# Attention and routed experts on eight cores: coarser weight gathers, earlier list and z gathers, first biases chosen on VectorE

**Profile.** The page is one execution under the profiler, slowest core; times in us unless marked ns, Lnnn a source line. Parts: engine busy times, 40 slices in busy tenths (PEclk is TensorE's granted clock), DMA queues, the critical chain, the costliest instruction groups (busy, mean ns, idle before and its releaser), DMA issues.

```text
span 1660.8 us, 26630 instructions; the slowest of 8 cores (1533.9 to 1660.8 us)
## 1 busy us (share of the span) xinstructions
PE 1284.0 (77%) x8163; PEld 649.2 (39%) x8163; DVE 573.1 (35%) x1316; ACT 602.0 (36%) x1600; POOL 407.5 (25%) x400
## 2 busy tenths in 40 slices
PE   0959898889989799217888889888887888888920
PEld 0313332223323233104555556555554555555610
DVE  3365765674445444601111112112111111112128
ACT  0225665656678576402122122112221222112317
POOL 2000000000000000142444443544344444444100
PEclk9979999899989899658898899998898989989975
DMA  9820112131364618449862999792882963492497
GB/s 182 136 52 14 52 56 81 45 77 52 44 112 44 108 49 107 176 80 186 176 118 46 167 217 174 136 177 40 147 153 44 194 115 49 97 196 39 114 277 293
DMA packets 66052, 191.94 MB, mean 116 GB/s; under 512 B 25440, under 2 KB 27984, under 8 KB 56528
## 3 DMA queue, kind: packets, MB, share of 16 engines
q0 software_dynamic: 47136, 125.14, 43.4%
q1 hardware_dynamic: 18784, 65.10, 12.8%
HBM read 462.74 MB, written 55.24 MB: 312 GB/s over the span
## 4 chain that ended last, share of the span: by engine, by line
PE 64%; issue 8%; DMA 8%; DVE 6%; another core or an unknown queue 5%; DVEq 4%; ACT 4%; SPq 0%; ACTq 0%; POOL 0%; POOLq 0%
PE pb L759 22%; PE pb L772 19%; PE pb L577 6%; PE pb L633 4%; PE pb L660 4%; PE pb L586 3%; DMA x1d<-xt 2%; PE pb L596 2%; PE pb L665 2%; ACT hT L895 2%; DVEq L914 2%; DMA zd<-zt 2%; DMA xr<-x 1%; DMA rwf<-rw 1%
## 5 line engine op out<-in xcount | busy, mean ns | idle before, releaser
L895 ACT ACTIVATE hT<-pb,b1s 128x256 bf16<-128x256 f32 x368 | 172.5, 474 | 647.1 <-PE pb L759 546.5
L818 ACT ACTIVATE slab<-pb 128x512 bf16<-128x512 f32 (+3 forms) x896 | 315.6, 471 | 202.3 <-PE pb L633 187.2
L759 PE MATMUL pb<-zTa,W1a 128*128 128x256 bf16 x1536 | 197.4, 289 | 78.7 <-ACT hT L895 58.3
L759 PE MATMUL pb<-zTb,W1b 128*128 128x256 bf16 x1408 | 186.5, 296 | 59.0 <-ACT hT L895 38.8
L759 PEld LDWEIGHTS pb<-zTa,W1a 128*128 128x128 bf16 x1536 | 148.5, 103 | 128.0 <-issue 93.9
L759 PEld LDWEIGHTS pb<-zTb,W1b 128*128 128x128 bf16 x1408 | 139.7, 105 | 106.4 <-issue 72.1
L772 PE MATMUL pb<-W2a,hT 128*128 128x512 bf16 x768 | 167.7, 379 | 0.0
L660 PE MATMUL pb<-slab,VS 128*64 128x512 bf16 (+3 forms) x640 | 126.6, 380 | 36.5 <-DVE slab L1076 34.2
L772 PE MATMUL pb<-W2b,hT 128*128 128x512 bf16 x704 | 153.7, 379 | 0.0
L459 POOL DMA_INDIRECT tab<-dat,posi x24 | 24.3, 1014 | 517.0 <-DVE posi L1001 513.8
L665 PE MATMUL pb<-slab,FS 128*64 128x512 bf16 (+3 forms) x640 | 119.4, 361 | 0.0
(11 more groups left out here) (228 smaller groups left out, 1437.6 us busy)
## 6 DMA issues: line engine op xcount, KB each, us to landing
x1f<-x1d SPq DMA_DIRECT2D x4, 2048.0 KB, 26.6
accf<-accd SPq DMA_DIRECT2D x8, 1024.0 KB, 13.0
y<-accf SPq DMA_DIRECT2D x16, 512.0 KB, 2.6
xt<-x SPq DMA_DIRECT2D x14, 512.0 KB, 4.3
x1d<-xt SPq DMA_DIRECT2D x14, 512.0 KB
xr<-x SPq DMA_DIRECT2D x13, 512.0 KB, 4.0
accd<-at SPq DMA_DIRECT2D x12, 512.0 KB
W2a<-w POOLq DMA_DIRECT2D x4, 1024.0 KB
```

Of the source, the lines that this page charges most:

```text
L759: r = e.matmul(PB[4 + fc % 2][:, 0:256], W1s[h][:, w0:w0 + 128], zT[h][:, cc * 256:(cc + 1) * 256], start=(cc == 0), stop=(cc == 7))
L818: r = e.activation(slab[it % 4][:, hp * 512 + a0:hp * 512 + a1], PB[2 * (it % 2) + hp][:, a0:a1], AF.Exp, bias=float(bias), scale=0.125)
L895: e.activation(hT[:, fc * 256:(fc + 1) * 256], PB[4 + fc % 2][:, 0:256], AF.Gelu, bias=b1s[p % 3][:, fc:fc + 1], scale=1.0).then_inc(s_ge, 1)
```

**Starting point.**

| what | value |
|---|---|
| median of 3 runs | 1657.93 us (1652.67 to 1669.98) |
| the profiled execution's own time | 1662.59 us |
| its span on the slowest core (core 1) | 1660.8 us |
| spans of cores 0 to 3 | 1614.5, 1660.8, 1578.0, 1641.4 us |
| spans of cores 4 to 7 | 1547.2, 1542.3, 1533.9, 1554.5 us |
| PE, PEld, DVE, ACT, POOL busy | 77, 39, 35, 36, 25% |
| DMA packets, MB, under 512 B | 66052, 191.94, 25440 |
| queue of GpSimd's DMAs (q0) | 47136 packets, 125.14 MB, 43.4% of 16 engines |

**Computes.**

```python
# x: (8, 2048, 1024)
x = x + _layernorm(_L0_attn_ref(_layernorm(x, axis=-1), Wq, Wk, Wv, Wo), axis=-1)   # 16 heads, causal
x = x + _layernorm(_L0_ffn_ref(_layernorm(x, axis=-1), ...), axis=-1)

def _L0_ffn_ref(x, ln_g, ln_b, rW, rb, W1, b1, W2, b2):       # E = 8 experts, top 2, hidden 2048
    z = _layernorm(x, ln_g, ln_b)
    probs = jax.nn.softmax(jnp.einsum('bth,he->bte', z, rW) + rb, axis=-1)
    topv, topi = jax.lax.top_k(probs, 2)
    mask = jnp.sum(jax.nn.one_hot(topi, E) * topv[..., None], axis=-2)
    w = mask / jnp.maximum(jnp.sum(mask, axis=-1, keepdims=True), 1e-08)
    hid = jax.nn.gelu(jnp.einsum('bth,ehf->btef', z, W1) + b1, approximate=False)
    outs = jnp.einsum('btef,efh->bteh', hid, W2) + b2
    return x + jnp.sum(outs * w[..., None], axis=2)
```

**Change tried.** Weight matrices are laid out and gathered in two halves each instead of four quarters; a half waits for the 8 column blocks that use its buffer. Each place has a list of its own in one tile, gathered four places ahead instead of three (four before the first place), and z goes three places ahead into four buffers instead of two into three. In a place's order of issues the scatter of the place before now comes ahead of everything but the list, the z gathers stand between the two weight matrices, and the list no longer waits for the scale of three places before. The gather of the first biases is gone: a table of all experts' is loaded at the start, place 0 takes its columns, and VectorE forms the columns of all places once by a one-hot product and a sum.

```diff
-    w1_in = din("w1", [E * 4 * 128, 4096], F32)
-    w2_in = din("w2", [E * 4 * 128, 4096], F32)
-    b1_in = din("b1h", [E * 128, 16], F32)
+    w1_in = din("w1", [E * 2 * 128, 8192], F32)
+    w2_in = din("w2", [E * 2 * 128, 8192], F32)
+    b1_in = din("b1h", [128, E * 16], F32)
...
+        b1a = vt("b1a", [128, 128], F32, CB + 2816)
...
         zg = [vt("zg%d" % i, [128, 2048], BF16, (164 + 4 * i) * KB) for i in range(3)]
+        zg.append(vt("zg3", [128, 2048], BF16, 192 * KB))
         zT = [vt("zTa", [128, 2048], BF16, 176 * KB), vt("zTb", [128, 2048], BF16, 180 * KB)]
-        b1s = [vt("b1s%d" % i, [128, 16], F32, 186 * KB + 64 * i) for i in range(3)]
-        lst = [vt("lst%d" % i, [128, 4], F32, 187 * KB + 32 * i) for i in range(6)]
-        toki = [vt("toki%d" % i, [128, 2], I32, 188 * KB + 32 * i) for i in range(6)]
-        idx = vt("idx", [128, 7 * NPL], I32, 189 * KB)
+        b1p = vt("b1p", [128, 16 * NPL], F32, 186 * KB)
+        lst = vt("lst", [128, 4 * NPL], F32, 187 * KB + 512)
+        toki = vt("toki", [128, 2 * NPL], I32, 188 * KB)
+        oneh = vt("oneh", [128, 8 * NPL], F32, 188 * KB + 256)
+        b1t = vt("b1t", [128, 12 * 128], F32, 196 * KB)
+        idx = vt("idx", [128, 6 * NPL], I32, 189 * KB)
         fst = vt("fst", [128, 16 * 20], F32, 190 * KB)
...
+        enum = cst[:, 81:89]
...
+            e.dma_start(out=b1a[:, :], in_=b1_in).then_inc(s_b1a, 16)
...
             def list_gather(p):
-                e.indirect_dma_start(out=lst[p % 6][:, :], out_offset=None, in_=tab4,
-                                     in_offset=bass.IndirectOffsetOnAxis(idx[:, p:p + 1], 0)).then_inc(s_ls[p % 6], 16)
+                e.indirect_dma_start(out=lst[:, 4 * p:4 * p + 4], out_offset=None, in_=tab4,
+                                     in_offset=bass.IndirectOffsetOnAxis(idx[:, p:p + 1], 0)
+                                     ).then_inc(s_ls if p < 4 else s_lq[p % 2], 16)
 
             def z_gather(p):
-                e.wait_ge(s_li, p + 1)
-                if p >= 3:
-                    e.wait_ge(s_t, 2 * (p - 2))
+                e.wait_ge(s_li, max(p - 2, 1))
+                if p >= 4:
+                    e.wait_ge(s_t, 2 * (p - 3))
                 for i in range(2):
-                    e.indirect_dma_start(out=zg[p % 3][:, i * 1024:(i + 1) * 1024], out_offset=None, in_=zd,
-                                         in_offset=bass.IndirectOffsetOnAxis(toki[p % 6][:, i:i + 1], 0)).then_inc(s_zg[p % 3], 16)
-
-            def b1_gather(p):
-                if p >= 3:
-                    e.wait_ge(s_ge, 16 * (p - 2))
-                e.indirect_dma_start(out=b1s[p % 3][:, :], out_offset=None, in_=b1_in,
-                                     in_offset=bass.IndirectOffsetOnAxis(idx[:, 6 * NPL + p:6 * NPL + p + 1], 0)).then_inc(s_b1[p % 3], 16)
+                    e.indirect_dma_start(out=zg[p % 4][:, i * 1024:(i + 1) * 1024], out_offset=None, in_=zd,
+                                         in_offset=bass.IndirectOffsetOnAxis(toki[:, 2 * p + i:2 * p + i + 1], 0)
+                                         ).then_inc(s_zg[p % 4], 16)
 
             def b2_gather(p):
                 if p >= 2:
...
                                      bounds_check=last_b2, oob_is_err=False).then_inc(s_b2[p % 2], 16)
 
             def w_gather(p, q):
+
                 h = p % 2
                 if p >= 2:
-                    if q < 4:
-                        e.wait_ge(s_h, 16 * (p - 2) + 4 * (q + 1))
-                    else:
-                        e.wait_ge(s_m2, 16 * (p - 2) + 4 * (q - 3))
-                src = w1_in if q < 4 else w2_in
-                col = (1 + q % 4) * NPL + p
-                dst = W1s[h] if q < 4 else W2s[h]
-                e.indirect_dma_start(out=dst[:, (q % 4) * 4096:(q % 4 + 1) * 4096], out_offset=None, in_=src,
+                    e.wait_ge(s_h if q < 2 else s_m2, 16 * (p - 2) + 8 * (q % 2 + 1))
+                src = w1_in if q < 2 else w2_in
+                col = (1 + q) * NPL + p
+                dst = W1s[h] if q < 2 else W2s[h]
+                e.indirect_dma_start(out=dst[:, (q % 2) * 8192:(q % 2 + 1) * 8192], out_offset=None, in_=src,
                                      in_offset=bass.IndirectOffsetOnAxis(idx[:, col:col + 1], 0),
-                                     bounds_check=last_w, oob_is_err=False).then_inc(s_wf[h][q], 16)
+                                     bounds_check=last_w if q < 2 else last_w2, oob_is_err=False
+                                     ).then_inc(s_wf[h][q], 16)
...
-            for p in range(3):
+            for p in range(4):
                 list_gather(p)
             e.wait_ge(s_zs, 16 * 16)
             z_gather(0)
-            b1_gather(0)
             b2_gather(0)
             z_gather(1)
             e.wait_ge(s_us, 16 * 16)
             e.wait_ge(s_x1s, 16 * 16)
-            for q in range(8):
-                w_gather(1, q)
-            b1_gather(1)
+            w_gather(1, 0)
+            w_gather(1, 1)
+            w_gather(1, 2)
+            w_gather(1, 3)
             b2_gather(1)
-            for p in range(NPL + 1):
-                if p + 3 < NPL:
-                    if p >= 3:
-                        e.wait_ge(s_y, p - 2)
-                    list_gather(p + 3)
-                if p + 2 < NPL:
-                    z_gather(p + 2)
-                    b1_gather(p + 2)
+            z_gather(2)
+            for p in range(NPL):
+
+                if p + 4 < NPL:
+                    list_gather(p + 4)
                 if p >= 1:
                     y_scatter(p - 1)
-                    if p + 1 < NPL:
-                        b2_gather(p + 1)
                 if p + 2 < NPL:
-                    for q in range(8):
-                        w_gather(p + 2, q)
+                    w_gather(p + 2, 0)
+                    w_gather(p + 2, 1)
+                if p + 3 < NPL:
+                    z_gather(p + 3)
+                if 1 <= p < NPL - 1:
+                    b2_gather(p + 1)
+                if p + 2 < NPL:
+                    w_gather(p + 2, 2)
+                    w_gather(p + 2, 3)
+            y_scatter(NPL - 1)
             e.wait_ge(s_ad, 32 * NPL)
...
-                e.wait_ge(s_zg[p % 3], 32 * (p // 3 + 1))
+                e.wait_ge(s_zg[p % 4], 32 * (p // 4 + 1))
...
-                    if fc % 4 == 0:
-                        e.wait_ge(s_wf[h][fc // 4], 16 * (p // 2 + 1))
+                    if fc % 8 == 0:
+                        e.wait_ge(s_wf[h][fc // 8], 16 * (p // 2 + 2 - h))
...
-                    if fc % 4 == 0:
-                        e.wait_ge(s_wf[h][4 + fc // 4], 16 * (p // 2 + 1))
+                    if fc % 8 == 0:
+                        e.wait_ge(s_wf[h][2 + fc // 8], 16 * (p // 2 + 2 - h))
...
-                e.wait_ge(s_b1[p % 3], 16 * (p // 3 + 1))
+                if p == 0:
+                    e.wait_ge(s_b1a, 16)
+                else:
+                    e.wait_ge(s_b1, 1)
+                b1 = b1p if p else b1a
                 if p >= 1:
                     e.wait_ge(s_m2, 16 * p)
                 for fc in range(16):
                     e.wait_ge(s_h, 16 * p + fc + 1)
                     e.activation(hT[:, fc * 256:(fc + 1) * 256], PB[4 + fc % 2][:, 0:256], AF.Gelu,
-                                 bias=b1s[p % 3][:, fc:fc + 1], scale=1.0).then_inc(s_ge, 1)
+                                 bias=b1[:, 16 * p + fc:16 * p + fc + 1], scale=1.0).then_inc(s_ge, 1)
...
+            e.tensor_tensor(ap(oneh, 0, [[8, NPL], [1, 8]]), ap(ev, 0, [[1, NPL], [0, 8]]),
+                            ap(enum, 0, [[0, NPL], [1, 8]]), ALU.is_equal)
...
-            def tokens(p):
-                e.wait_ge(s_ls[p % 6], 16 * (p // 6 + 1))
-                if p >= 6:
-                    e.wait_ge(s_ad, 32 * (p - 5))
-                e.tensor_copy(toki[p % 6][:, :], ap(lst[p % 6], 0, [[2, 2]])).then_inc(s_li, 1)
+            def tokens(p, n):
+                e.tensor_copy(ap(toki, 2 * p, [[2, n], [1, 2]]), ap(lst, 4 * p, [[4, n], [2, 2]])).then_inc(s_li, 1)
...
-            for p in range(3):
-                tokens(p)
+            e.wait_ge(s_ls, 16 * 4)
+            tokens(0, 4)
             turned(0)
+
+            e.wait_ge(s_b1a, 16)
+            e.wait_ge(s_x1s, 16 * 16)
+            for lo, hi in ((0, 12), (12, NPL)):
+                m = hi - lo
+                e.tensor_tensor(ap(b1t, 0, [[128, m], [8, 16], [1, 8]]), ap(oneh, 8 * lo, [[8, m], [0, 16], [1, 8]]),
+                                ap(b1a, 0, [[0, m], [1, 16], [16, 8]]), ALU.mult)
+                e.drain()
+                r = e.reduce_sum(b1p[:, 16 * lo:16 * hi], ap(b1t, 0, [[8, 16 * m], [1, 8]]), axis=AX)
+                e.drain()
+            r.then_inc(s_b1, 1)
...
-                if p + 3 < NPL:
-                    tokens(p + 3)
+                if p + 4 < NPL:
+                    e.wait_ge(s_lq[p % 2], 16 * (p // 2 + 1))
+                    tokens(p + 4, 1)
...
```

(59 more changed lines are left out.)

**Estimate beforehand.** The prediction took TensorE to set the expert stage's pace where undisturbed, with about 190 us lost to waits. From 1658 us it took 22 (start) and 48 (late Gelus), added 5 (halves): 1593 us, range 1535 to 1645.

**Effect.** Change in run time: -4.7%.

The changed kernel takes 1578.55 us (median of 4 runs, 1573.76 to 1604.72) against 1656.50 us of the kernel before (4 runs): the ratio is 0.9527, with a 95% interval of 0.9488 to 0.9566. Runs in a second, slower state, into which any kernel of 8 cores falls now and then, are left out of this ratio and of every comparison that follows. The profiled execution took 1573.76 us.

What follows compares the result with a forecast made beforehand.

Steps and rivals of the forecast that it cites:

- The late signals as a burst of issues: Inside the places, ScalarE's Gelu is held 95.3 us during GpSimd's back-to-back gathers; about half, 48 us, was to go.
- The wait for the first biases at the start: Before the expert places, 22.99 us read as ScalarE waiting for place 0's gathered biases; 22 us was to go.
- Halves start later and give 5 us back: In the weight gathers, later starts of the first halves were to cost some 5 us.
- VectorE's choice of biases: A few operations on VectorE, beside an engine a quarter busy; no time was added for it.
- The slowest core: Expert stage of the slowest core: 23 places in 832 us, 36.2 us each, about 190 us lost, nearly all inside first layers.
- The way to the slower side: Waits not tied to issues, halves late: 22 us won, some 2.5 us lost in each of 21 places; 1689 us; slower 0.07.

**Why the prediction was right in the total, and where its steps missed.**

The main cause of the 4.7% is this: GpSimd issues fewer gathers per place (10 instead of 15), spread over the place instead of in one burst, and on cores 0 to 3 the signals that release the Gelus are no longer late. "Late Gelus" are the time by which Gelus inside a first layer start later than the 0.87 us after one another at which undisturbed ones start. They fell from 122, 132, 84 and 114 us on cores 0 to 3 to 9, 14, 18 and 35 us, while cores 4 to 7, which had almost none, kept their spans within 9 us. That issues do it is shown by an experiment: five gathers per place that move nothing, added to the changed kernel, raised late Gelus from 10, 11, 19 and 35 us to 37, 86, 54 and 112 us and cost 47 us (1562.65 to 1609.65 us). How much is due to their number and how much to their order is not separated. The table of biases alone, the weights in halves alone, and the new order with the lists and z gathered earlier alone each gave about 2%, on two other sets of runs (ratios 0.9822, 0.9769 and 0.9749 to the kernel before), although the last kept all 15 issues. Multiplied they would make 0.9354, while all three together have 0.9560; this fits that they cure the same waits and then meet the weights.

- **The late signals as a burst of issues, not as work of ScalarE or TensorE.** The prediction read ScalarE's waits without a releaser, 95.3 us on core 1, as an effect of GpSimd's burst of issues. Right, and borne out by the empty gathers. It took half of them away, 48 us. This is the term that was mis-sized: on the same core 1 late Gelus fell by 118 us (132 to 14), and its span by 130.8 us (1660.8 to 1530.0). A third fewer issues, better spread, did not take away a third or a half of the lateness but nine tenths. With the bias gather alone taken out of the kernel before, 14 issues, it was 48, 58, 41 and 68 us. It is not proportional to the count.
- **The wait for the first biases at the start, 22 us kept nearly whole.** The prediction took 22.99 us without a releaser, ahead of the first Gelu of core 1, for a wait for the gathered biases of the first place. The trace does not bear that out. The gather was issued 28 us before that Gelu (728.70 and 757.09 us), and on core 4 the same gather landed 2.7 us after its issue. About 7 us of the stretch was z being turned and first matmuls, which remain; for 14.46 us TensorE was held for the Gelu, by what is not shown. The wait for biases that the profile names is that of the second place: ScalarE idle for 22.7 us on core 3, which held TensorE for 7.4 us, and 36.0 us on core 5, which held it for 20.7 us. Both waits are gone, but z of the third place now comes late (a wait of 14.2 us on core 3). From the first turn of z to the first Gelu of the third place core 1 took 95.6 us before and 80.2 us after, core 3 93.3 and 82.0 us, cores 4 to 7 87 to 89 and 73 to 81 us: 15 us are kept on core 1, 11 on core 3, and 6 to 14 on cores 4 to 7.
- **Halves start later and give 5 us back.** Mis-sized: on core 3 TensorE now waits 39.1 us for weights, on core 1 13.8 us. Not all of that is the halves. With quarters put back into the changed kernel core 3 waited 21.0 us for weights instead of 36.8 us, and yet the kernel was slower, not faster (0.9653 of the kernel before, against 0.9560). The waits are in good part work that late Gelus had hidden: most places take 29 us now, and a change of expert still has all its weights to bring through one queue.
- **VectorE's choice of biases, put at nothing.** It came to 8.6 us of VectorE on core 1, beside the first Gelus, and held none of them. The prediction called the engine a quarter busy; it was busy for 35% of the span. Two issues of GpSimd that fell beside this work took 2.65 and 2.91 us instead of about 1.0 us.
- **The slowest core.** The sum was made on core 1 alone, and for core 1 it is far off: 1593 us against a span of 1530.0 us. After the change core 3 sets the time; its places took 100 us more than 29 us each, those of the other cores 39 to 68 us. Core 1 won 130.8 us, core 3 69.5 us, and the maximum moved by 88.9 us (1660.8 to 1571.9). So it is luck that the total, 1593 us against 1578.55 us, came out near: a late-signal term 70 us too small stood against a start and weights that were judged too kindly and a second core, left out of the sum, that won half as much.
- **The way to the slower side**, 1689 us by waits that are not tied to issues and by halves that arrive late, did not come: halves alone made the kernel before faster, ratio 0.9769.

Open is how an issue makes a signal late, and why on cores 0 to 3 (with quarters put back once also on cores 6 and 7). The trace shows the late release but no releaser. By time alone it proves little: in the kernel before 207 of the 215 late Gelus of cores 0 to 3 had an issue of GpSimd beside them, but so had 85% of equally long stretches without a late Gelu, and cores 4 to 7 had the same issues and hardly a late Gelu. The empty gathers brought more issues, longer bursts and 144 small packets each at once, so which of these matters is not shown. Putting the small bias gather back gave 1569.87 us in the one run that can be compared, too little to rank it against an empty gather.

**What to carry to other kernels.**

An indirect gather whose rows are all out of bounds is not free: here 105 of them cost 47 us on the slowest core, though GpSimd was idle for 74% of its span (57% of the expert stage) and no data moved. Where waits of engines have no releaser in the profile, look at what GpSimd issues in the microseconds ahead of them, try to put small gathers together into tables or larger pieces, and add empty ones as a test, since falling together in time shows little. Make the sum for every core that could become the slowest, since the waits that hold one core hide the waits behind them.

**What the runs showed of the hardware.**

- An empty gather of 128 rows took about 1.0 us on GpSimd, as one that moves a whole half of the weights did, and left 144 packets (15,120 for 105).
- Beside a VectorE product of 128x1536 and one of 128x1408 elements, two issues of GpSimd took 2.65 and 2.91 us.
- Identical programs on the cores of one chip differ: late Gelus of 84 to 132 us on cores 0 to 3 and 5 to 15 us on cores 4 to 7 in one execution of the kernel before.
- A wait's row named "remote" can hold both late signals and plain waits: it rose from 106.9 to 177.4 us on core 3 when the bias gather went, while TensorE's wait for Gelus fell from 85.5 to 48.5 us.
